# A recommendation tower: sparse rows scaled and mixed at 64 wide, variance from a Gram matrix, relays as products with the identity, three steps of depth

**Trace summary.** How to read it: one execution, slowest core, us unless ns; L and a number is a source line. 1 busy time by engine, 2 the same in 40 slices (tenths; PEclk the granted TensorE clock), 3 DMA queues, 4 the chain that set the end, 5 groups by cost and what they waited for, 6 DMA issues and landing times.

```text
span 186.7 us, 5190 instructions
## 1 busy us (share of the span) xinstructions
PE 160.3 (86%) x1778; PEld 121.5 (65%) x1778; DVE 138.6 (74%) x423; ACT 116.1 (62%) x483; POOL 101.3 (54%) x108
## 2 busy tenths in 40 slices
PE   6978989776796965999999869999997799859895
PEld 3544564555685754787998646799985477544694
DVE  2596456963559998987999798889997988990421
ACT  3040565674387969756789976848999843890130
POOL 2787787777877777877777877777720000000000
PEclk9978999995588798799999999999999999996999
DMA  4654255511111111111111111111100000000000
GB/s 126 162 150 129 66 177 160 142 32 23 32 26 23 33 30 21 28 28 29 30 31 24 32 28 22 28 28 24 25 14 0 0 5 0 5 0 0 0 4 0
DMA packets 7882, 8.01 MB, mean 43 GB/s; under 512 B 4091, under 2 KB 4757, under 8 KB 7862
## 3 DMA queue, kind: packets, MB, share of 16 engines
q0 software_dynamic: 3328, 3.41, 10.6%
q1 hardware_dynamic: 4534, 4.34, 7.7%
HBM read 7.74 MB, written 0.00 MB: 41 GB/s over the span
## 4 chain that ended last, share of the span: by engine, by line
PE 26%; DVE 24%; issue 18%; POOL 17%; ACT 10%; DMA 2%; DVEq 1%; SPq 0%; ACTq 0%
POOL emb L367 17%; PE pL L516 7%; PE pA L487 6%; DVE pairsT L350 5%; DVE ss L916 4%; PE pY L474 3%; DVE tx L937 3%; DVE y L908 3%; PE pL L513 2%; ACT sq L685 2%; ACT pairsT L783 2%; DVE wstat L961 1%; DVE extraT L353 1%; PE pT L464 1%; PE pZ L502 1%
## 5 line engine op out<-in xcount | busy, mean ns | idle before, releaser
L367 POOL DMA_INDIRECT emb<-in_tables,rows_sb x104 | 101.1, 972 | 34.8 <-issue 30.8
L487 PEld LDWEIGHTS pA<-mix_sb,yn 128*128 128x128 f32 x256 | 41.9, 203 | 13.8 <-DVE yn L900 10.7
L487 PE MATMUL pA<-mix_sb,yn 128*128 128x192 f32 (+4 forms) x256 | 44.5, 320 | 6.8 <-DVE yn L900 6.7
L701 ACT ACTIVATE sq<-y 128x512 f32<-128x512 f32 x32 | 20.1, 628 | 21.9 <-DVE y L908 21.9
L474 PE MATMUL pY<-ws_sb,embT 128*128 128x256 f32 x104 | 31.2, 416 | 1.9 <-ACT embT L677 1.8
L685 ACT ACTIVATE sq<-pY 128x128 f32<-128x128 f32 x104 | 27.2, 278 | 5.4 <-PE pY L474 5.4
L908 DVE SCALAR_TENSOR_TENSOR y<-pA,gs_sb,shift 128x512 f32<-128x512 f32 x32 | 23.5, 735 | 3.8 <-PE pA L487 3.7
L677 ACT ACTIVATE embT<-pT 128x256 f32<-128x256 f32 (+1 forms) x32 | 11.7, 365 | 19.0 <-PE pT L464 19.0
L916 DVE TENSOR_REDUCE ss<-sq 128x16 f32<-128x512 f32 x32 | 21.7, 678 | 1.4 <-ACT sq L701 1.2
L474 PEld LDWEIGHTS pY<-ws_sb,embT 128*128 128x128 f32 x104 | 19.4, 213 | 5.0 <-ACT embT L677 3.4
L937 DVE TENSOR_TENSOR tx<-y,rstd 128x512 f32<-128x512 f32 x32 | 22.1, 691 | 0.0
(11 more groups left out here) (100 smaller groups left out, 190.1 us busy)
## 6 DMA issues: line engine op xcount, KB each, us to landing
emb<-in_tables,rows_sb POOLq DMA_INDIRECT x104, 2.5
w_sb<-in_w SPq DMA_DIRECT2D x5, 256.0 KB
wl_sb<-in_wl SPq DMA_DIRECT2D x4, 256.0 KB, 3.9
dense_sb<-in_dense SPq DMA_DIRECT2D x1, 512.0 KB, 3.7
w_sb<-in_w SPq DMA_DIRECT2D x1, 512.0 KB
wsi_sb<-in_wsi SPq DMA_DIRECT2D x1, 208.0 KB
fold_sb<-in_fold SPq DMA_DIRECT2D x1, 132.0 KB
wd_sb<-in_wd SPq DMA_DIRECT2D x1, 128.0 KB, 3.8
```

Source lines behind the costliest of these rows:

```text
L367: nc.gpsimd.indirect_dma_start(emb[:, t, :], None, tables[:, :], bass.IndirectOffsetOnAxis(rows_sb[:, c:c + 1], 0)).then_inc(gathered[u], 16)
L487: mm = nc.tensor.matmul(pA[u % 2][:, PROJ * first:PROJ * (first + count)], yn[:, tile, :], mix_sb[:, col // PROJ:col // PROJ + count, :].r ...
L701: act.activation(sq2[:, u % 2], y2[:, u % 2], ACT.Square).then_inc(squared2, 1)
```

**Old kernel.**

- time, median of 3: 187.15 us
- the profiled execution's own time: 188.55 us
- its span: 186.7 us
- busy: PE, DVE, ACT, POOL: 160.3, 138.6, 116.1, 101.3 us
- mean granted clock of TensorE: 0.936 of full speed
- Y, L474, PE, x104: 31.2 us busy
- A, L487, PE, x256: 44.5 us busy
- Z, L502, PE, x1024: 15.4 us busy
- squares of Y and their sums, L685, ACT: 27.2 and 21.9 us busy
- scaling, L900, DVE, x32: 17.0 us busy, 532 ns each
- affine of the second normalization, L908, DVE, x32: 23.5 us busy, 735 ns each
- its sum of squares, L916, DVE, x32: 21.7 us busy, 678 ns each
- its scaling, L937, DVE, x32: 22.1 us busy, 691 ns each
- relays into `pairsT`, L350 DVE and L783 ACT: 19.0 and 14.7 us busy
- gathers, L367, POOL, x104: 101.1 us busy, 972 ns each; 34.8 us idle before them, of which "issue" 30.8
- chain that ended last: PE 26%, DVE 24%, issue 18%, POOL 17%, ACT 10% of the span

**Reference program.**

```python
e = stack([tbl_n[ids[:, n]] for n in range(26)], axis=1)        # 512 samples, 26 tables, 64 wide
x = layer_norm(dense_t @ Wd.T, gd, bd)                          # (512, 256) -> (512, 128)
y = layer_norm(einsum('bnd,ed->bne', e, Ws), gs, bs)            # 64 -> 128, normalized over the 128
y = einsum('bne,pn->bep', y, Wsi)                               # 26 tables mixed to 32
y = layer_norm(y, gsi, bsi)                                     # over the 32
T = concatenate([x[:, None, :], swapaxes(y, 1, 2)], axis=1)     # 33 vectors of 128 for each sample
Z = einsum('bnd,bmd->bnm', T, T)                                # their products, 528 below the diagonal
z = (layer_norm(Z[:, TRIL_I, TRIL_J] @ Wl.T, gl, bl) * mask)    # 528 -> 512, 384 kept
h = relu(concatenate([z, dense_t], 1) @ W_top1 + b_top1)        # 768 -> 512
y = relu(h @ W_top2 + b_top2) @ W_top3                          # 512 -> 256 -> 1
```

**Modification.** The unit stays at 16 samples, now eight from each half of the quarter, whose rows of 64 stand side by side in tiles of 128. Y is gone: the sum of squares of a projected row comes from the row times the Gram matrix of the centred weights (U, 128 columns where Y had 256), a product with the row and a sum, both on VectorE. The row is scaled at 64 wide, two rows mixed at once (M), and the mixed columns projected (P), two products over 64 partitions each. The relays become products with blocks of the identity (`permute`) after every second unit, with one copy and two small ones on ScalarE and one predicated copy on VectorE. Z stands three steps behind T. `emb` holds all four quarters, so gathers wait for no transpose. The loads of setup are reordered, and one goes through ScalarE's queue. Loops are unrolled.

```diff
-        LAG_Y, LAG_YN, LAG_A, LAG_Y2, LAG_T, LAG_Z = 1, 2, 2, 3, 4, 5
+        LAG_Y2, LAG_Z = 2, 3
...
-                    after(pool, transposed, UNITS * (q - 1) + u + 1)
...
-            def stage_y(q, u):
...
-                    mm = nc.tensor.matmul(pY[u % 2][:, 2 * E * j:2 * E * (j + 1)], embT[:, u % 2, P * j:P * (j + 1)],
-                                          ws_sb[:, :, :].rearrange("p t e -> p (t e)"), start=True, stop=True)
-            def stage_a(q, u):
...
-                        pA[u % 2][:, PROJ * first:PROJ * (first + count)], yn[:, tile, :],
-                        mix_sb[:, col // PROJ:col // PROJ + count, :].rearrange("p b c -> p (b c)"),
+            def stage_u(n):
...
+                    mm = pe.matmul(pT[:, 2 * P + P * k:2 * P + P * (k + 1)], embT[:, n % 2, P * k:P * (k + 1)],
+                                   gram[:, :], start=True, stop=True)
+            def stage_m(n):
...
+                for t, first, count, col in MIX[u]:
+                    mm = pe.matmul(
+                        pM[:, PROJ * first:PROJ * (first + count)], embs[:, q % 2, t, :],
+                        mix_sb[:, col:col + count, :].rearrange("p b c -> p (b c)"),
...
+            def stage_p(n):
+                pe.wait_ge(m_ready, n + 1)
+                after(pe, y2_ready, n)
+                for half in range(2):
+                    rows = slice(D_SPARSE * half, D_SPARSE * (half + 1))
+                    mm = pe.matmul(pA[:, 512 * half:512 * half + HALF_UB * PROJ], ws_sb[rows, :], m_sb[rows, n % 2, :],
+                                   start=True, stop=True)
+            def permute(part):
+                q, r = divmod(part, PARTS)
+                pe.wait_ge(cross_copied, 2 * part + 2)
...
+                for b4 in range(BLOCK):
+                    for j in range(LANES):
+                        lo, hi = 0 if j == 0 else 1, PERM if j == LANES - 1 else PERM - 1
+                        mm = pe.matmul(
+                            pX[PROJ * j:PROJ * (j + 1), PG * (PERM * b4 + lo):PG * (PERM * b4 + hi)],
+                            eye_sb[:, PROJ * b4:PROJ * (b4 + 1)],
+                            crossed[:, q, r, LANE_Q * j + lo:LANE_Q * j + hi, :].rearrange("p c g -> p (c g)"),
+                            start=True, stop=True)
...
+            def step(s):
+                if s < ALL:
+                    stage_t(s)
+                if 0 <= s - 1 < ALL:
+                    stage_m(s - 1)
+                if 0 <= s - LAG_Z < ALL:
+                    stage_z(s - LAG_Z)
+                if s < ALL:
+                    stage_u(s)
+                if 0 <= s - 1 < ALL:
+                    stage_p(s - 1)
+                if part_at(s) is not None:
+                    permute(part_at(s))
...
-            def square1(q, u):
...
-                for t in range(w):
-                    a = act.activation(sq1[:, u % 2, t, :], pY[u % 2][:, E * t:E * (t + 1)], ACT.Square,
-                                       accum_out=ss1[:, u % 2, t:t + 1])
+            def copy_m(n):
...
+                act.activation(m_sb[:, n % 2, :], pM[:, 0:HALF_UB * PROJ], ACT.Copy).then_inc(m_ready, 1)
...
+            def copy_lower(part):
...
+                act.activation(part_columns(q, r, 0, PAIR_TILES), permuted_slots(1, 1 + PAIR_TILES), ACT.Copy)
+                extra = part_columns(q, r, LANE_Q, SLOTS)
+                act.activation(extra[0:PROJ], permuted_slots(0, 1)[0:PROJ], ACT.Copy)
+                act.activation(extra[X_ROWS:P], permuted_slots(PERM - 1, PERM)[X_ROWS:P],
+                               ACT.Copy).then_inc(lower_ready, 1)
...
-                V.tensor_tensor(yn[:, lo:hi, :], pY[u % 2][:, 0:w * E].rearrange("p (t e) -> p t e", e=E),
-                                rstd1[:, u % 2, 0:w, None].broadcast_to([P, w, E]), ALU.mult).then_inc(yn_ready, 1)
+            def product(n):
...
+                dve.tensor_tensor(prod[:, n % 2, 0:w], pT[:, 2 * P:2 * P + w],
+                                  emb[:, q, lo:hi, :].rearrange("p k d -> p (k d)"), ALU.mult).then_inc(prod_ready, 1)
+            def sum1(n):
...
+                dve.tensor_reduce(ss1[:, n % 2, 0:w // D_SPARSE],
+                                  prod[:, n % 2, 0:w].rearrange("p (t d) -> p t d", d=D_SPARSE),
+                                  AX.X, ALU.add).then_inc(summed1, 1)
+            def scale1(n):
...
+                dve.tensor_tensor(embs[:, q % 2, lo:hi, :].rearrange("p k (t d) -> p (k t) d", d=D_SPARSE),
+                                  emb[:, q, lo:hi, :].rearrange("p k (t d) -> p (k t) d", d=D_SPARSE),
+                                  rstd1[:, n % 2, 0:w, None].broadcast_to([P, w, D_SPARSE]),
+                                  ALU.mult).then_inc(scaled, 1)
+            def copy_upper(part):
...
+                dve.copy_predicated(
+                    part_columns(q, r, 0, PAIR_TILES),
+                    upper_sb[:, None, :, None].broadcast_to([P, BLOCK, PAIR_TILES, PG]),
+                    permuted_slots(1 + PAIR_TILES, 1 + LANE_Q)).then_inc(upper_ready, 1)
+            def step(s):
...
+                if 0 <= s - LAG_Y2 < ALL:
+                    affine2(s - LAG_Y2)
+                if s < ALL:
+                    product(s)
+                    sum1(s)
+                if 0 <= s - LAG_Y2 < ALL:
+                    sum2(s - LAG_Y2)
+                if s < ALL:
+                    invert1(s)
+                    scale1(s)
+                if 0 <= s - LAG_Y2 < ALL:
+                    invert2(s - LAG_Y2)
+                    norm2(s - LAG_Y2)
+                if part_at(s) is not None:
+                    copy_upper(part_at(s))
```

More of the change, by code:

```diff
@@ L40 @@
 UNITS = 8
-UB = QB // UNITS
-TILES = QB * N_SPARSE // P
-PERIOD = TILES // 2
+ALL = QUARTERS * UNITS
+HALF_UB = 8
+UB = 2 * HALF_UB
+HALF_TILES = QB // 2 * N_SPARSE // P
+TILES = 2 * HALF_TILES
 BLOCK = P // PROJ
-GROUPS = QB // BLOCK
+PARTS = 4
 UG = UB // BLOCK
-SW = PROJ + 2
+PG = 2 * UG
+LANES = 4
+LANE_Q = PROJ // LANES
+SLOTS = LANE_Q + 1
+CROSS = PROJ + 2
+ONE, X_AT = 0, PROJ + 1
+PERM = LANE_Q + 2
+PAIR_TILES = LANE_Q // 2
 KD = D_DENSE // P
@@ L51, with unit_pairs @@
 K1, K2 = H1 // P, H2 // P
[L52 to L61, removed]
+X_ROWS, SX_ROW, CONST_ROW = P - PROJ, PROJ, PROJ + 1
+RING = 2 * UNITS
+LABEL = [LANES * (at % LANE_Q) + at // LANE_Q for at in range(PROJ)]
+def unit_pairs():
+    need = [-(-(HALF_UB * N_SPARSE * (u + 1)) // P) for u in range(UNITS)]
     return [(a, b) for a, b in zip([0] + need[:-1], need)]
@@ L67, in segments @@
     out, col = [], 0
-    for u in range(UNITS // 2):
+    for u in range(UNITS):
         segs = []
-        lo, hi = UB * u, UB * (u + 1)
-        for t in range(PERIOD):
+        lo, hi = HALF_UB * u, HALF_UB * (u + 1)
+        for t in range(HALF_TILES):
             first = max(lo, t * P // N_SPARSE)
@@ L224, in tower @@
         wl_ready = sem("wl_ready")
-        gathered = [sem(f"gathered{u}") for u in range(UNITS)]
+        gathered = [sem(f"gathered{n}") for n in range(ALL)]
         transposed = sem("transposed")
         embT_ready = sem("embT_ready")
-        projected = sem("projected")
+        gram_applied = sem("gram_applied")
+        prod_ready = sem("prod_ready")
         summed1 = sem("summed1")
@@ L243, in tower @@
         cross_copied = sem("cross_copied")
[L245 to L248, removed]
+        permuted = sem("permuted")
+        lower_ready = sem("lower_ready")
+        upper_ready = sem("upper_ready")
         linked = sem("linked")
@@ L269, in after @@
         def after(eng, semaphore, value):
-            if not (isinstance(value, int) and value <= 0):
+            if value > 0:
                 eng.wait_ge(semaphore, value)
[L274 to L299, removed]
@@ L315, in tower @@
[L315 to L320, removed]
+        LAST = QUARTERS - 1
+        LAG_Y2, LAG_Z = 2, 3
+        TOP_LOADS = 16 * (KTOP + 6)
+        WARM_START = 4
+        WX_STEP = 6
+        LINKS = {11: (-1, 1), 12: (1, 3), 13: (3, PAIR_TILES)}
+        LINKED = 13
+        Z_STEP = 14
+        TOP1_DENSE = {13: (0, 2), 14: (2, K1)}
+        TOP1 = {15: (0, 2), 16: (2, K1)}
+        RELU1 = 16
+        TOP2 = 17
@@ L334, in hz_bank, with part_at @@
[L334 to L339, removed]
-        block = ctx.enter_context(nc.Block())
[L343 to L354, removed]
+        def part_at(s):
+            n = s - 3
+            return n // 2 if n % 2 == 1 and 0 <= n < ALL else None
@@ new lines, in quarters_at, with quarter_at, hz_bank, dense_q @@
+        def quarters_at(s, table):
+            return [(q, table[s - UNITS * q]) for q in range(LAST) if s - UNITS * q in table]
+        def quarter_at(s, offset):
+            q, left = divmod(s - offset, UNITS)
+            return q if left == 0 and 0 <= q < LAST else None
+        def hz_bank(q, k):
+            return pZ if q == LAST and k < HZ_ON_ACT else pL
+        def top1_out(q, c):
+            return TOP1_BANKS[c] if q == LAST else pW[:, QB * c:QB * (c + 1)]
```

(160 more changed lines are left out.)

646 lines of the change are left out of this document (284 added, 362 removed).

**Outcome.** The kernel now needs 5.1% more time.

The changed kernel takes 197.28 us in the median, beside 188.35 us for the kernel before on the same chips: a ratio of 1.051 (95% interval 1.046 to 1.056). The ratios in this document are of means and leave out runs more than 1.5% above the fastest of the same kernel, here three of the ten of the kernel before. The profiled execution took 196.0 us, its span is 194.2 us, 7.5 more than before.

What follows compares the result with a forecast made beforehand. Gathers bound the kernel up to unit 10 (49.0 us), then engines: 22 units at 4.35 us reach 144.7, the last link starts at 159.2, 17.1 more make the span 176.3, the time 176.8 us; range 170.5 to 184.5.

Steps and rivals of the forecast that it cites:

- with the wait for Z and U some 4.35: Steps after the tenth unit: VectorE's work about 3.7 us, with the wait 4.35 us a step, little over the gathers' pace.
- TensorE hardly gains: TensorE's work: Y and A halve, but P puts back 25 to 33 us and the permutations 9 to 14.
- U and M halve Y and A: TensorE's products: U and M in place of Y and A take 38 us instead of 76.
- ScalarE's saving: ScalarE's work: loses 49 us of squares and 15 of relays, for some 25 of copies.
- The strongest way to slower: P over 64 partitions doesn't overlap; Z, U and product wait across engines: 4.95 us a step, 190 us; slower 0.11.
- The start: Up to unit 10 the chain hangs on the gathers, ending with a landing at 49.0 us.
- What lies behind the last transpose: From the last transpose at 144.7 us: last link starts at 159.2, then 17.1 us to the end.

**Why the prediction was wrong.**

The forecast was 176.8 us; the changed kernel takes 197.3 us, 5.1% more than before. The main cause: a step became longer, 5.00 instead of 4.30 us between the 17th and the 32nd unit's transpose, because TensorE's queue, worked off in the program's order, now holds two waits on another engine within one step (U behind ScalarE's copy of the transpose, P behind ScalarE's copy of the mix) and the permutation products as well. With the next unit's transpose a step ahead and the permutations left out the step was 4.31 us and the kernel 4% faster than before (ratio 0.961); each alone left it at 1.012 and at 1.006 to 1.018.

Of the 20.5 us between forecast and result, 14.3 lie in the 22 steps from the tenth unit's transpose to the last (110.0 us, forecast 95.7, which is also what the kernel before took), 3.1 ahead of them and 0.6 behind. The other 2.6 lie between span and time: the forecast added 0.5 us, but the profiled execution took 1.8 us more than its span and the median of the runs 1.3 more than that.

**The failed step: "with the wait for Z and U some 4.35".** The prediction took VectorE's work, 3.7 us a step, added a single wait of 0.65, and let that be the step. VectorE's work was right, 3.77 us (56.55 busy over 15 steps); the wait was 1.23 us. What was left out is that VectorE's product waits for U, U for whatever stands ahead of it on TensorE, that for P of the step before, and P for a copy that stands behind a square on ScalarE, which waits for VectorE. In the first of the two steps that carry a link norm (the normalization of the link product) P stood still for 1.52 us, and the next unit's transpose, behind it in the queue, with it. VectorE idled 18.5 us in 15 steps instead of 7.0. Swapping the copy of the mix and the square on ScalarE, nothing else, took 5.5 us off the 15 steps, some 1.6 of them (an estimate from the rows in the section on the hardware) because the granted clock no longer fell in that step.

**"TensorE hardly gains"** was right in direction and too kind: U, M, P and permutations take 81.9 us, Y and A took 75.7. P (23.5) lies a little below its range of 25 to 33, the permutations (12.3) in theirs; the sized term that failed is "U and M halve Y and A": 46.1 us, not 38. Half the columns did not halve a short burst: four records of 128 columns took 0.71 us in U, four of 256 1.03 us in Y. Y from the timeline of the kernel before, then P and U from that of the changed kernel:

```profile
83.65 1.03 PE L474 MATMUL pY<-ws_sb,embT 128*128 128x256 f32 x4
...
84.95 0.70 PE L458 MATMUL pA<-m_sb,ws_sb 64*128 64x256 f32 x4
...
88.22 0.71 PE L436 MATMUL pT<-gram,embT 128*128 128x128 f32 x4
```

ScalarE's saving was overstated as well, 39 us in the forecast and 25.5 measured.

**The strongest way to slower** (P over 64 partitions doesn't overlap, and the engines wait for each other) was named beforehand: 4.95 us a step and 190 us. Its second half, engines waiting for each other within a step, is what the runs showed, at 5.00 us. Its first half is not: P's two products over 64 partitions do overlap, four records of 256 columns in 0.70 us where Y's four took 1.03. The Trainium skill says that products on different row groups run at once (TensorE: Matmul & The Clock Gate, "Part 3: Packing small matmuls — row/col tiling"); this trace agrees, for a part of the length.

**The start** was 3 us off: the tenth unit's transpose started at 52.1 us, not at 49.0. The gathers keep their pace (995 ns each, after 972), and the last one of that unit even starts at 45.3 us, before at 46.6; so the changed kernel falls behind its gathers earlier. VectorE was busy 38.7 of these 52.1 us, before 29.8 of 49.1. No run tried this by itself, and among the traces of the changed kernel's variants that start lay between 50.2 and 53.9 us.

**What lies behind the last transpose** was right: 31.6 us forecast, 32.2 measured, 41.9 before. 9.8 us were won there, and 17.3 lost ahead of it. That the win comes from the shallower pipe and the relays' new form is argued; no run took them apart.

**How firm this is.** That the order of the queues and the permutations together make the loss is shown by the runs. How it divides is not fixed: over the 13 of 15 steps without a link norm the permutations alone are worth 1.3 us and the transpose a step ahead alone 2.6, both together 6.8, as if each hid the other; with the two steps that carry a link norm, over 16 steps, 5.4 and 5.5 us singly make 10.3. Permutations done twice cost only 1.3% of the time where their absence gave 3 to 4.5%, and leaving them out also frees ScalarE's copies from a wait. That TensorE's work alone paced the kernel before doesn't hold either: 6.4 us more of Z in its 15 steps cost 2.6. The Trainium skill warns that TensorE's busy share is a poor measure of how near the engine is to its limit, since products are pipelined (Perfetto Trace Analysis, "Identifying the Most-Contended Engine"). This case doesn't show that of the kernel before: 4.2 us of its 64.5 stood as idle, and 3.4 of them were filled when Z was done twice.

**What to carry to other kernels.**

When a change removes work from two engines, go through each in-order queue for one step and ask of every instruction what the one ahead of it waits for; a chain that leaves an engine and comes back within the step can hold all that stands behind it, unless a step lies between. A long wait is cut where it starts, here by two calls in ScalarE's order, and not on the engine that shows it. Try two suspected causes together as well as singly: here each alone was worth 1.3 and 2.6 us in 13 steps, and both 6.8.

**What the runs showed of the hardware.**

More work on TensorE stood beside a higher granted clock. Between 40 and 75 us the kernel before was granted 0.78 of full speed in its trace; in the one with each transpose done twice it was 1.00. The kernel before:

```profile
40.00:75.00 35.00, 25.70 (x350) 21.15 (x348) 26.05 (x78) 25.19 (x105) 26.77 (x28) 0.78 0.15 28
```

With the transposes twice:

```profile
40.00:75.00 35.00, 22.64 (x371) 18.84 (x370) 27.83 (x83) 27.31 (x111) 26.69 (x28) 1.00 0.16 28
```

More instructions have less busy time, since at the lower of the two levels (1.2 and 2.4 GHz) each is longer: 73 ns busy a record before, 61 with the transposes twice. That the added transposes raised the clock is not shown: there is one trace of each kernel, the mean clocks of their runs overlap (0.936 to 0.972 before, 0.954 to 0.991), and the median time of both is 187.9 us.

The changed kernel lost clock inside a step with a link norm: after 2.9 us busy in the 5 us up to 120, the longest gap 1.52, the mean clock of the next 5 us was 0.66.

```profile
115.00:120.00 5.00, 2.90 (x53) 2.15 (x52) 4.43 (x12) 2.04 (x7) 3.78 (x5) 1.00 0.18 31
120.00:125.00 5.00, 5.00 (x86) 4.69 (x84) 2.13 (x5) 2.87 (x10) 3.78 (x5) 0.66 0.14 27
```

The permutations then took 1.19 instead of 0.71 us, and from their start to the next transpose stood 3.47 us; with ScalarE's copy of the mix ahead of its square, and the clock at 1.00, it was 1.91. So some 1.6 of the 2.1 us by which that step became shorter are the clock, which is why removing the wait gave more than the wait itself. The same gap did not bring the clock down everywhere: with the permutations left out P also waited 1.52 us in that step, and the clock stayed at 1.00. The same kernel ran from 196.0 us (clock 0.965) to 198.6 (0.939), so differences below a per cent between single runs say little here.
